# Four graph layers on sorted edges: each pair of edge tiles is prepared once and kept in a ring

### Which function is being tuned?

```python
# layer 0: mean of neighbours
out = (segment_sum(x[src], dst) / max(counts, 1)) @ W_l.T + x @ W_r.T + b_r
# layer 1: edge attributes (384) times gathered rows
e = edge_attr @ W_edge.T + b_edge
agg = segment_sum(e * (x @ W_node.T + b_node)[src], dst)        # then silu and splines
# layer 2: logmap of x[src], x[dst], times edge_weight, summed by dst, then expmap
# layer 3: gate
ei = concatenate([x[src], edge_attr], -1)                       # attributes: 64
core = maximum(ei @ W1 + b1, 0) @ W2 + b2
gate = sigmoid(ei @ Wg + bg)
out = segment_sum(gate * core, dst) + x                         # then a normalisation
# after each layer: x = layernorm(x + layer(x))
```

### What does the change do?

Pairs are counted apart from steps. The loops for gathers, loads, products and messages run over the 313 pairs; what a step needs of a pair is kept in a ring (the gathered rows in layer 0, the message in layer 1, with 32 places; the high and low parts of the message in the gate layer, with 24), and TensorE finds the pair's place by registers that it loads from a table. Only the one-hots, the segment matmuls and the sums into `agg` run for 332 steps; when all pairs are through, 19 steps are left, unrolled. The stage `setup` is gone: the tables are made at the head of edges_mean, the relative `dst` by ScalarE there, step by step, and `src_t` and `ew_t` (now for layer 2 alone) in edges_spline. The weights are loaded between attribute loads of layer 0. In the gate layer the Relu stands ahead of the copy of the attributes on ScalarE, and on VectorE the split of the attributes (`stack_low`) comes behind the gate sum, and the sum into `agg` ahead of the message. The loops of layer 0 and of the gate layer are unrolled 32 and 24 times on some engines. Layer 2 keeps its loop.

```diff
-PAIRS = NG + W - 1
+STEPS = NG + W - 1
 R = 4
+S = 8
+RING = 32
+GRING = 24
+BEHIND = W
+SLOT = 5
+SLOTS = 4
+THIRDS = -(-4096 // GRING)
...
+def pairs(eng, n=NG, slots=R, static=1):
+
+    for i in rounds(eng, n // slots, static):
...
+class Slots:
+
+
+
+
+
+    def __init__(self, k, eng, lag):
+        self.k, self.eng, self.lag = k, eng, lag
+
+    def __call__(self, u, j):
+        place = 0 if isinstance(u, int) else j % SLOTS
+        if place == 0:
+            self.word = self.eng.value_load(self.k.slot_row[0:1, bass.DynSlice(u - self.lag, 1)], min_val=0, max_val=2 ** (SLOT * SLOTS) - 1)
+        return self.eng.snap((self.word >> (SLOT * place)) & (2 ** SLOT - 1)).with_bounds(min_val=0, max_val=GRING - 1)
+
+
+def pair_of(eng, s, w):
+
+
+    p = (w * -1) + s if isinstance(s, int) else s - w
+    return eng.snap(p).with_bounds(min_val=0, max_val=LAST)
+
+
+def ring_slot(eng, p):
+
+    return eng.snap(p & (RING - 1)).with_bounds(min_val=0, max_val=RING - 1)
...
 def edges_mean(nc, k, sb, ps, sem):
+        rows = tmp("l0_rows", [P, RING, G, AW])
+        hot = tmp("l0_hot", [P, S, G, P])
+        idx = tmp("l0_idx", [P, RING, G], I32)
+        attr = tmp("l0_attr", [P, S, KC1, P])
+        made = tmp("l0_made", [P, MADE, D])
...
+                weights, n = weight_loads(k, sp, loaded), 0
+                for u in range(NG):
                     wait(sp, multiplied, u + 1 - S)
-                    t = sp.value_load(k.tile_row[0:1, bass.DynSlice(u * G, 1)], min_val=0, max_val=T - G)
-                    sp.dma_start(attr[:, j, :, :], k.ea1[bass.DynSlice(t, 1), :, :, :].rearrange("g p c e -> p (g c) e")
-                                 ).then_inc(attr_in[j], 16)
+                    sp.dma_start(attr[:, u % S, :, :], k.ea1[u * G, :, :, :]).then_inc(attr_in[u % S], 16)
+                    if u == S:
+                        sp.wait_ge(xs_zero, 1)
+                    if u >= S and u % 6 == 0:
+                        for _ in weights:
+                            n += 1
+                            break
...
+                for u, i, j in pairs(pool, slots=RING):
+                    if j % BATCH == 0:
+                        indices_ready(pool, idx_set, i * (RING // BATCH) + j // BATCH + 1, issued)
+                    gather_pair(nc, pool, j, idx, rows[:, :, :, 0:D], k.x, gathered)
...
+                def indices(b):
+
+                    if reached(b, EARLY):
+                        act.wait_ge(summed, b * BATCH + BATCH - RING + BEHIND)
...
+                def relate(s, j):
+
+                    w = here(s, j)
+                    nc.scalar.activation(table_cols(k.rel_t, s), table_cols(k.dst_p, pair_of(act, s, w)), ACT.Identity, bias=col(k.base, w)).then_inc(rel_in, 1)
...
+                act.wait_ge(src_ready, 1)
+                for b in range(EARLY):
+                    indices(b)
+                act.wait_ge(win_in, 1)
+                act.wait_ge(tables_in, 1)
+                for u, i, j in pairs(act, slots=S, static=STATIC):
+                    relate(u, j)
+                    if j % BATCH == 1 and reached(u, EARLY * BATCH - BATCH):
+                        indices(i * (S // BATCH) + 1 + j // BATCH)
...
+                def node_ids(s, j):
+                    dve.wait_ge(rel_in, s + 1)
+                    one_hots(nc, k, s, j, hot, hot_ready)
...
+                for s in range(NG, STEPS):
+                    node_ids(s, s % S)
+                    accumulate(nc, k, dve, s - LAG, there(s, 0), seg[(s - LAG) % BANKS], AW, summed, added)
...
+                def segment(u, s, j, w):
+                    slot = ring_slot(pe, pair_of(pe, s, w))
+                    wait(pe, added, s + 1 - BANKS)
+                    pe.wait_ge(hot_ready, s + 1)
+                    for e in range(G):
+                        last = nc.tensor.matmul(seg[j % BANKS][:, 0:AW], hot[:, j, e, :], rows[:, bass.DynSlice(slot, 1), e, :].rearrange("p o f -> p (o f)"),
+                                                start=(e == 0), stop=(e == G - 1))
+                    last.then_inc(summed, 1)
...
+                for u, i, j in pairs(pe, slots=RING):
+                    products(u, i * (RING // S) + j // S, j % S)
                     if reached(u, AHEAD):
-                        segment(u - AHEAD, i if j >= AHEAD else i - 1, (j - AHEAD) % S)
-                for u in range(PAIRS - AHEAD, PAIRS):
-                    segment(u, u // S, u % S)
+                        arrived(u - AHEAD, i if j >= AHEAD else i - 1, (j - AHEAD) % RING)
+                        segment(u, u - AHEAD, (j - AHEAD) % S, here(u, j))
+                for s in range(NG - AHEAD, STEPS):
+                    if s < NG:
+                        arrived(s, s // RING, s % RING)
+                    segment(s, s, s % S, here(s + AHEAD, 0))
...
 def edges_spline(nc, k, sb, ps, sem):
-        msg = tmp("l1_msg", [P, R, G, D])
+        msg = tmp("l1_msg", [P, RING, G, D])
...
+                def by_step(s, j):
+
+                    p = pair_of(act, s, here(s, j))
+                    nc.scalar.activation(table_cols(k.src_t, s), table_cols(k.src_p, p), ACT.Copy)
+                    nc.scalar.activation(table_cols(k.ew_t, s), table_cols(k.ew_p, p), ACT.Copy)
+
                 for u, i, j in pairs(act):
                     wait(act, msg_ready, u + 1 - R)
-                    set_indices(nc, k, idx, u, j, idx_set)
+                    set_indices(nc, idx, k.src_p, u, j, idx_set)
+                    by_step(u, j)
+                for s in range(NG, STEPS):
+                    by_step(s, s % R)
...
+                def segment(s, j, w):
+                    slot = ring_slot(pe, pair_of(pe, s, w))
+                    if not isinstance(s, int) or s < NG:
+                        pe.wait_ge(msg_ready, s + 1)
+                    pe.wait_ge(hot_ready, s + 1)
+                    wait(pe, added, s + 1 - R)
                     for e in range(G):
-                        last = mm(seg[j][:, 0:D], hot[:, j, e, :], msg[:, j, e, :], start=(e == 0), stop=(e == G - 1))
...
 def edges_gate(nc, k, sb, ps, sem):
...
-        high = tmp("l3_high", [P, 2, G, D], FP32R)
-        low = tmp("l3_low", [P, 2, G, D], FP32R)
+        high = tmp("l3_high", [P, GRING, G, D], FP32R)
+        low = tmp("l3_low", [P, GRING, G, D], FP32R)
...
+                def split_high(u, j):
+
                     act.wait_ge(msg_ready, u + 1)
-                    wait(act, summed, u - 1)
-                    F(high[:, b, :, :], msg[:, b, :, :], ACT.Copy).then_inc(high_in, 1)
+                    wait(act, summed, u - GRING + BEHIND)
+                    F(high[:, j % GRING, :, :], msg[:, j % 2, :, :], ACT.Copy).then_inc(high_in, 1)
...
                 for u in range(AHEAD):
                     indices(u, u)
                 stack_up(0, 0, 0)
-                for u, i, j in pairs(act):
+                for u, i, j in pairs(act, slots=GRING):
                     b = j % 2
-                    stack_up(u + 1, i + (j + 1) // R, (j + 1) % R)
                     act.wait_ge(hid_made, u + 1)
                     wait(act, core_made, u - 1)
                     F(hidT[:, b, :, :, :], p_hid[b][:, :, :].rearrange("p c (g e) -> p c g e", e=P), ACT.Relu).then_inc(hid_in, 1)
-                    indices(u + AHEAD, (j + AHEAD) % R)
+                    if not isinstance(u, int) or u + 1 < NG:
+                        stack_up(u + 1, i + (j + 1) // GRING, (j + 1) % GRING)
+                    if not isinstance(u, int) or u + AHEAD < NG:
+                        indices(u + AHEAD, j + AHEAD)
                     act.wait_ge(gsum_in, u + 1)
                     wait(act, msg_ready, u - 1)
                     F(gate[:, b, :, :], gsum[:, b, :, :], ACT.Sigmoid).then_inc(gate_in, 1)
                     if reached(u, 1):
-                        split_high(u - 1, 1 - b)
-                split_high(PAIRS - 1, (PAIRS - 1) % 2)
+                        split_high(u - 1, (j - 1) % GRING)
+                split_high(NG - 1, NG - 1)
...
                 stack_low(0, 0)
-                for u, i, j in pairs(dve):
+                for u, i, j in pairs(dve, slots=GRING):
                     b = j % 2
-                    stack_low(u + 1, (j + 1) % R)
                     if reached(u, 2):
-                        split_low(u - 2, b)
-
-                    one_hots(nc, k, u, j, hot, hot_ready)
+                        split_low(u - 2, (j - 2) % GRING)
+                    one_hots(nc, k, u, j % R, hot, hot_ready)
                     dve.wait_ge(gate_made, u + 1)
                     wait(dve, gate_in, u - 1)
-                    V.tensor_tensor(gsum[:, b, :, :], p_gate[b][:, :, :], rows[:, j, :, D:2 * D], ALU.add).then_inc(gsum_in, 1)
+                    V.tensor_tensor(gsum[:, b, :, :], p_gate[b][:, :, :], rows[:, j % R, :, D:2 * D], ALU.add).then_inc(gsum_in, 1)
+                    if not isinstance(u, int) or u + 1 < NG:
+                        stack_low(u + 1, j + 1)
+                    if reached(u, 3):
```

(186 more changed lines are left out.)

412 lines of the change are left out of this document (159 added, 253 removed).

### What did one profiled run look like?

How to read it: one execution, slowest core, us unless ns; L and a number is a source line. 1 busy time by engine, 2 the same in 40 slices (tenths; PEclk the granted TensorE clock), 3 DMA queues, 4 the chain that set the end, 5 groups by cost and what they waited for, 6 DMA issues and landing times. The chain is left out here.

```text
span 4404.2 us, 98580 instructions
## 1 busy us (share of the span) xinstructions
PE 3817.0 (87%) x19982; PEld 3213.7 (73%) x19983; DVE 3007.7 (68%) x9989; ACT 1603.3 (36%) x4525; POOL 2615.3 (59%) x2791
## 2 busy tenths in 40 slices
PE   5999999989999999885777777754999999999995
PEld 4777777777777777674666666642999999999995
DVE  4444444456565565686777877776788888888888
ACT  0000000020000000384555555556555555555554
POOL 5777777737777777402777777721544544444543
PEclk7999999999999999996999999987999999999997
DMA  7888888827777777402443343311666666666663
GB/s 205 237 233 238 235 235 236 234 80 235 233 234 228 231 232 230 121 1 60 107 106 106 106 106 106 106 33 55 179 172 172 172 172 172 172 172 172 172 172 96
DMA packets 457429, 722.58 MB, mean 164 GB/s; under 512 B 76597, under 2 KB 347837, under 8 KB 457285
## 3 DMA queue, kind: packets, MB, share of 16 engines
q0 software_dynamic: 149696, 437.90, 37.1%
q1 hardware_dynamic: 259781, 239.79, 17.9%
q10 hardware_dynamic: 47808, 43.54, 2.8%
HBM read 664.35 MB, written 56.57 MB: 164 GB/s over the span
## 5 line engine op out<-in xcount | busy, mean ns | idle before, releaser
L357 POOL DMA_INDIRECT l_rows<-p_table,l_idx x664 | 629.8, 949 | 644.9 <-ACT l_idx L348 540.6
L348 ACT ACTIVATE l_idx<-src_t 128x2 int32 (+1 forms) x1341 | 264.3, 198 | 1524.3 <-DVE l_msg L703 772.8
L357 POOL DMA_INDIRECT l_rows<-x_table,l_idx x672 | 637.0, 948 | 271.3 <-issue 173.0
L357 POOL DMA_INDIRECT l_rows<-h_table,l_idx x664 | 643.4, 969 | 216.6 <-issue 172.5
L357 POOL DMA_INDIRECT l_rows<-in_x,l_idx x664 | 629.2, 948 | 219.5 <-issue 190.1
L364 DVE TENSOR_SCALAR l_hot<-iota,rel_t 128x128 f32<-128x128 f32 (+1 forms) x2672 | 678.6, 303 | 60.9 <-issue 53.1
L372 DVE TENSOR_TENSOR agg<-agg,l_seg 128x257 f32 (+1 forms) x1332 | 553.6, 416 | 173.3 <-issue 134.2
L1715 PE MATMUL l_p_core<-w,l_hidT 128*128 128x256 f32 x2656 | 626.6, 378 | 0.0
L1200 PE MATMUL l_seg<-l_rows,l_hot 128*128 128x257 f32 x1344 | 389.5, 416 | 201.3 <-DVE agg L372 182.8
L1715 PEld LDWEIGHTS l_p_core<-w,l_hidT 128*128 128x128 f32 x2656 | 502.1, 189 | 66.7
L459 PE MATMUL l_prod<-we,l_attr 128*128 128x256 f32 x1992 | 486.0, 380 | 4.9 <-DMA l_attr<-in_ea 4.9
(11 more groups left out here) (324 smaller groups left out, 7653.0 us busy)
## 6 DMA issues: line engine op xcount, KB each, us to landing
l_attr<-in_ea SPq DMA_DIRECT2D x664, 192.0 KB
l_attr<-in_ea SPq DMA_DIRECT2D x666, 64.0 KB
e_table<-l_made ACTq DMA_DIRECT2D x332, 128.0 KB
l_made<-e_table SPq DMA_DIRECT2D x332, 128.0 KB
l_rows<-x_table,l_idx POOLq DMA_INDIRECT x672, 2.8
l_rows<-in_x,l_idx POOLq DMA_INDIRECT x664
l_rows<-h_table,l_idx POOLq DMA_INDIRECT x664
l_rows<-p_table,l_idx POOLq DMA_INDIRECT x664
```

Of the source, the lines that this page charges most:

```text
L348: nc.scalar.activation(idx[:, j, :], table_cols(k.src_t, u), ACT.Copy).then_inc(idx_set, 1)
L357: nc.gpsimd.indirect_dma_start(rows[:, j, e, :], None, table, bass.IndirectOffsetOnAxis(idx[:, j, e:e + 1], 0)).then_inc(gathered[j], 16)
```

### What were the times without the change?

| what | value |
| --- | --- |
| time, median of 3 runs | 4408.58 us (4406.5 to 4416.78) |
| the profiled execution's own time | 4406.01 us |
| its span in the profile | 4404.2 us |
| busy over the span | PE 87%, DVE 68%, POOL 59%, ACT 36% |
| first gather of layer 0 (GpSimd, L357) | at 61.27 us |
| last sum added to `agg` in layer 0 (VectorE, L372) | begins at 895.81 us |
| in 200 to 800 us, L372: idle before it put down to issue | 9.6 us in 14 waits, longest 0.8 |

### What was expected?

GpSimd was taken to bound layer 0, GpSimd and TensorE layer 1, VectorE and ScalarE the changed gate layer. Gains of 16 + 40 (layer 0), 16 - 9 (layer 1) and -10 (gate) gave 53 us, hence 4355 us, range 4295 to 4400.

### Faster or slower?

The edit saved 2.3% of the run time.

The kernel took 4311.4 us (median of 4 runs, 4308.0 to 4314.3) against 4410.6 us before on the same chip (4 runs): a ratio of 0.9774 with a 95% interval of 0.9757 to 0.9791, 99 us less. The two profiled spans are 4404.2 and 4311.0 us, 93 us apart. The bounds of the stages come from the timelines of both kernels: the start of the first gather and of the last sum into `agg` of each layer. The last column compares how long each stage took.

What follows compares the result with a forecast made beforehand.

Steps and rivals of the forecast that it cites:

- 19 pairs go out of each of three loops at the pace of before, 48, 48 and 72 us: Layers 0, 1 and gate: dropping 19 of 332 pairs saves 48, 48 and 72 us, before the tail's cost.
- a tail of 19 steps without a pair, 1.7 us each, 32 us a layer: End of each of three layers: 19 steps with one-hots, register load and sum, 1.7 us each, cost 32 us per layer.
- the first gather at about 16 us, and 5 us for the weights loaded beside layer 0: Layer 0: first gather at about 16 us instead of 61 gains 45 us, less some 5 us for weights loaded alongside.
- TensorE's register work for the ring costs 9 us in layer 1: Layer 1: TensorE's register work for the ring place may add 0.03 us a pair, about 9 us.
- the new order of operations in the gate layer makes VectorE's low split wait for ScalarE's high copy, a cycle of 3.90 us: Gate layer: waiting for the high copy adds 0.79 us, the old 0.68 us wait goes; 3.79 becomes 3.90 us a pair.
- with visible register loads some 3.95 us a pair: Gate layer: register loads bring the 3.90 us cycle to 3.95 us; 0.16 us over 313 pairs takes back 50 us.
- the gate layer ends up 10 us longer: Gate layer: 40 us net from fewer pairs, minus 50 us for the slower cycle, gives -10 us.

### Why was the prediction right in its range and too careful in its sum?

The forecast was 4355 us (4295 to 4400) and a gain of 53 us; the kernel took 4311 and gained 99. Direction and range held, the centre was 44 us too high. The main cause of the gain is that layer 0 ends 71 us earlier. 51 of them come from merging the set-up stage into layer 0, so that the first gather goes at 10.5 us instead of 61.3, while GpSimd issues gathers without a break in both kernels (1.25 us each). That this start counts nearly in full is shown by a run in which only the first gather was held back by 18.1 us: layer 0 ended 17.3 us later. The other 20 us there, and 23 in layer 1, are what 19 pairs fewer save (48 us a layer), less what the 19 steps without a pair cost at the end (26 to 27); this is worked out from the traces, and no run took the ring out alone. In layer 1 the same code also varied between traces (826 to 838 us in the four kernels with a ring, 850 to 859 in the four without), so its 23 us are good to some 10; the means of the two groups lie 21 us apart.

- **Forecast: 19 pairs go out of each of three loops at the pace of before, 48, 48 and 72 us.** Right in layers 0 and 1: the pace stayed at 2.50 and 2.55 us a pair. In the gate layer the pace did not stay, as forecast.
- **Forecast: a tail of 19 steps without a pair, 1.7 us each, 32 us a layer.** Mis-sized: in layers 0 and 1 a step takes 1.29 us from sum to sum. The estimate had put VectorE's one-hots, register load and sum in a row; in the trace VectorE waits up to 0.5 us a step for TensorE, whose matmuls take 1.13 us. From the last gather to the last sum both layers take 31.1 us where they took 4.3 and 5.2, and from the last gate sum to the last block sum the gate layer takes 32.5 where it took 6.4: the tails add 27, 26 and 26 us, together 17 less than forecast.
- **Forecast: the first gather at about 16 us, and 5 us for the weights loaded beside layer 0.** Mis-sized: 10.5 us, and nothing for the weights.
- **Forecast: TensorE's register work for the ring costs 9 us in layer 1.** Not there, and no measured row stood behind it: gathers follow each other at 1.27 us in both kernels. With the tail, layer 1 gained 23 us and not 7.
- **Forecast: the new order of operations in the gate layer makes VectorE's low split wait for ScalarE's high copy, a cycle of 3.90 us.** Right: the changed kernel's median step is 3.89 us against 3.78, with a wait of 0.70 us for that copy. The new order put alone into the kernel before cost 39 us, 0.12 us a step. One number of the sum was loose: its two rows give 1.34 - 0.60 = 0.74 us, not the 0.79 it added; the trace has the split 1.38 us after the message's start, thus 0.78. With both old orders put back in the changed kernel the step was 3.83 us, not 3.78, so a smaller cost of 0.04 to 0.05 us lay under the cycle, and its source is open.
- **Forecast: "with visible register loads some 3.95 us a pair".** The mean fitted (3.96 by the gathers), but by luck: the reason was wrong. What lifts the mean above 3.89 is a pause of 2.0 to 2.7 us once in 24 steps, at the turn of VectorE's loop: there it jumps back to its start, and instructions are fetched again. The kernel before with nothing changed but that loop, from 4 to 24 steps in its body, took 33 us more; with 8 steps it took the same time.
- **Forecast: the gate layer ends up 10 us longer.** It is 0.0 longer. Its sum from the traces: -72 for 19 pairs at 3.79, +26 for the tail, +30 for 0.10 us over 300 steps, +17 for eleven turns (59.7 us against 11 x 3.89), together +1.

The failed step is thus in the sizes: 17 us too much for the tails, 11 for the start and the weights, 9 for registers in layer 1, and 3 in the gate layer (50 forecast, 30 + 17 measured). They make up the 40 us between the forecast gain of 53 and the 93 by which the profiled spans differ. The turns of the loop were no term of the sum at all, though layer 2 of the kernel before already showed them (pauses of 4.2 to 4.5 us once in 24 steps).

Putting both old orders back in the changed kernel shortened the gate layer by only 15 us: the steady step fell by no more than 0.06 us, and the eleven steps at the loop's turn grew from 59.7 to 65.2 us in sum. In every pause at a turn of the gate layer that was read (44, in four kernels) VectorE went on 1.9 to 2.4 us after the last packet of instructions began to load; why that packet starts sooner under one order than under another is not explained. Also open is layer 2, whose loop is the same and which took 3.7 us more. That difference is no noise (872.3 to 872.7 us in four kernels with the ring, 868.8 to 869.7 in four without), and it lies behind the layer's last gather: 32.5 us from there to the last sum instead of 28.3.

### What carries over to other kernels?

Work of a preparing stage that the first real instruction does not need can go beside the first layer, and if one engine is full there from its first instruction, the earlier start counts nearly in full. When operations of a loop are put in another order, follow the chain through every engine: two operations that seemed mere filler between a producer and its user on the same engine were hiding a hop over ScalarE, and taking them away cost 0.12 us a step in the kernel before and 0.06 in the ring kernel. Unroll no further than the buffers need: look for idle time "issue" once per turn, and at the instruction queue's packets in a steady stretch. In the kernels here whose VectorE loop turned without a pause in the gate layer there were none.

### What did the runs show of the hardware?

At the turn of a VectorE loop of 398 or 422 instructions in the gate layer the engine stood for 2.0 to 4.1 us, by kernel (2.0 to 2.7, 2.7 to 3.0, 3.0 to 3.4 and 3.5 to 4.1 us in eleven turns each), with 46 to 56 packets in the instruction queue over 900 us. With 76 or 144 instructions in the body there was no pause and no packet. A body of 561 instructions, layer 2's, stood 4.2 to 4.5 us a turn in the kernel before and 2.9 to 3.2 in the changed one. In the 44 turns of the gate layer VectorE went on 1.9 to 2.4 us after the start of the last instruction packet.

128-row gathers followed each other on GpSimd at 1.25 us, 0.95 busy and 0.30 between them, over all 626 gathers of layer 0.
